# A graph layer on one core: edge tiles gathered once into a ring of 32, one accumulator, landings counted by SyncE

## The chip, the cores and the metric

The kernel runs on one core of a Trainium2 chip. The metric is the device time of one execution in microseconds (us), the median of several runs; lower is better. The engines are named as the profile names them: PE is TensorE (its weight loads are PEld), DVE is VectorE, ACT is ScalarE, POOL is GpSimd, SP is SyncE.

## The reference, cut to what matters

The layer takes 3125 nodes of 256 features and 53,125 directed edges `src`, `dst`. Three parts are summed: a graph convolution, a linear-attention block with a small feed-forward net (FFN), and, on the result, a mixture of eight experts. The change is in the convolution alone:

```python
xn = _layernorm(x, axis=-1)
deg = segment_sum(ones, src, N)
w = dinv_sqrt[src] * dinv_sqrt[dst]
h = segment_sum(w[:, None] * xn[dst], src, num_segments=N)   # the change is in how this sum is formed
h = h @ W + b
gnn = where(h >= 0, h, 0.2 * h)
x = x + gnn + mix(xn)          # mix: attention and FFN
x = x + moe(_layernorm(x))     # two of eight experts for each node
```

All tensors are float32. 

## The kernel before

The 3125 nodes are `NT` = 25 tiles (blocks) of 128 rows. Ahead of the edge stage DVE sorts the edges by `src`, PE counts degrees, and PE, ACT and POOL run the first attention pass (pass 1) for all 25 node tiles. A table `y_table` in HBM receives the normalized rows, already scaled by `dinv`.

The sorted edges form `ET` = 416 tiles of 128 edges. The sum is formed in `STEPS` = 440 steps, since a tile whose edges straddle two blocks is used for both: step s uses tile t and block s - t, so that each step moves either the tile or the block on by one. `path`, a row in SBUF, holds the tile number of each step; SP writes it through HBM (L1433, L1435). Steps are handled in 55 groups of `R` = 8. One step is this:

- ACT copies the tile's column of 128 row numbers from `dst_i` into `idx_g` (`indices`, L1159).
- POOL issues an indirect DMA that gathers those 128 rows of `y_table`, 128 KB, into one of 16 buffers, `rows_of[half][u]` (`gathers`, L1331). It waits for the index, and for the step 16 earlier to have been summed. The first 16 gathers are written out; the others stand in a loop of 16.
- DVE builds a 128x128 matrix `hot` that says which edge belongs to which row of the block (`make_hots`, L526).
- PE multiplies `hot` by the rows into an eighth of four PSUM banks (`edge_steps`, L944). For every even step it waits until DVE has added what stood in that bank.
- DVE adds the product to the block's rows of h (`sum_rows`, L533): even steps to `h_all`, odd ones to `h_odd`. It starts a group of adds once all eight of its steps are summed (`summed`), and an add waits for the add two back (`added`).

A group's work is woven into other work: groups 0 to 24 with the second attention pass (`pass2`), the next 27 with the FFN (`ffn_front`, `ffn_back`, staggered by a tile), the last three stand alone. In DVE's queue a tile of pass 2 is: adds of group t-1, the tile's own arithmetic, hots of group t+1. A tile of the FFN is: the next tile's normalization (L560), adds, the bias and statistics (L624, L549, L546), hots. On PE a tile is its matmuls and then the eight steps. Ahead of an add group and a hot group DVE loads eight tile numbers into registers (`group_at`, L517).

After the last add comes the combine stage, tile by tile: ACT scales `h_all` and `h_odd` by `dinv` (L1206), PE transposes and adds both by four matmuls against the identity (L1009) and applies `W`; POOL (L1358, L1360, L1363) and DVE put the parts together. Then follow the router and the experts, which the change leaves alone.

`h_odd` is zeroed by POOL (L1324) after pass 1 and ahead of the first gather. The POOL line for gathers of the expert stage, used below for comparison, is L1377; it is written out without a loop and reads its row numbers from a column of a resident tile.

Of the kernel before, what the change touches and what calls it, by code (L numbers as in the profile page):

```python
# [41 lines left out]
def gps_layer(nc, x, src, dst, gnn_w, gnn_b, wqkv_t, ln1_g, ln1_b, w1_t, b1, w2_t, b2, ln2_g, ln2_b,  # L42
# [38 lines left out]
    with ExitStack() as ctx:  # L81
# [58 lines left out]
        h_odd = carve(arena_b, at, NT * D)  # L140
# [5 lines left out]
        odd = H_AT - R * D - R * P  # L146
        rows_odd = [carve(arena_b, odd + u * D, D) for u in range(R)]
        hot_odd = [carve(arena_b, odd + R * D + u * P, P) for u in range(R)]
        assert NT * D + SC + NT * D <= odd
# [14 lines left out]
        rows_of, hot_of = (rows_g, rows_odd), (hot_g, hot_odd)  # L164
# [39 lines left out]
        idx_g = sb("idx_g", [P, 2 * R], I32)  # L204
# [71 lines left out]
        idx_ready = sem("idx_ready"); gathered = sems("gathered", 2 * R)  # L276
# [19 lines left out]
        def bank(k):  # L296
            return ps[:, k, :]
# [50 lines left out]
        def _(dve):  # L348
# [176 lines left out]

            def make_hots(g, half):  # L526

                at_tile, at_block = group_at(g)
                for u in range(R):
                    V.tensor_scalar(hot_of[half][u], iota[:, 0:P], block_at[:, ds(at_block[u], 1)],  # L530
                                    src_f[:, ds(at_tile[u], 1)], ALU.add, ALU.is_equal).then_inc(hot_ready, 1)

            def sum_rows(g):  # L533
                at_block = group_at(g)[1]
                for u in range(R):
                    if u == 0:
                        dve.wait_ge(summed, g * R + R)
                    if u > 1 or i_is_late(g):
                        dve.wait_ge(added, g * R + (u - 1))
                    block_h = (h_all, h_odd)[u % 2][:, ds(at_block[u] * D, D)]  # L540
                    V.tensor_tensor(block_h, block_h, step_sum(u), ALU.add).then_inc(added, 1)  # L541
# [27 lines left out]
            def pass2(i, b, t, tail):  # L569
                if i_is_late(t):  # L570
                    sum_rows(t - 1)
# [20 lines left out]
                make_hots(t + 1, 1 - b)  # L592
# [4 lines left out]
            dve.wait_ge(s_hzero, 3)  # L597
            dve.wait_ge(s_ytab, 32)
            make_hots(0, 0)
            node_tiles(dve, pass2)  # L600
            sum_rows(FF - 3)
            make_hots(FF - 1, 0)
# [9 lines left out]
            def ffn_front(i, b, t, tail):  # L612
                dve.wait_ge(a_tp[b], i)
                normed(work[b][1], tile_of(xn_all, t), t).then_inc(a_x1[b], 1)
                if not i_is_late(t):
                    sum_rows(FF - 2)
                    make_hots(FF, 1)
# [14 lines left out]
            for g in range(FF + NT, GROUPS):  # L632
                sum_rows(g - 1)
                if g + 1 < GROUPS:
                    make_hots(g + 1, (g + 1) % 2)
# [211 lines left out]
        def _(pe):  # L847
# [95 lines left out]

            def edge_steps(turn, half):  # L944
                g = turn * 2 + half
                for u in range(R):
                    pe.wait_ge(gathered[half * R + u], 16 * (turn + 1))
# [3 lines left out]
                    T.matmul(step_sum(u), hot_of[half][u], rows_of[half][u], start=True,  # L951
# [163 lines left out]
        def _(act):  # L1115
# [40 lines left out]
            act.wait_ge(s_prow, 16)  # L1156
            tiles = [act.alloc_register(f"act_tile{u}") for u in range(R)]

            def indices(turn, half):  # L1159

                g = turn * 2 + half
                act.reg_load(tiles, path[0:1, ds(g * R, R)])
                for u in range(R):
                    t = act.snap(tiles[u], min_val=0, max_val=ET - 1)
                    if i_is_late(turn):
                        act.wait_ge(gathered[half * R + u], 16 * turn)
                    A.activation(idx_g[:, half * R + u:half * R + u + 1], dst_i[:, ds(t, 1)],  # L1167
                                 ACT.Copy).then_inc(idx_ready, 1)

            indices(0, 0)  # L1170

            def pass2(i, b, t, tail):
# [4 lines left out]
                indices(i + b, 1 - b)  # L1177

            node_tiles(act, pass2)
            indices(FF // 2, 0)  # L1180
            indices(FF // 2, 1)

            def ffn(i, b, t, tail):
# [10 lines left out]
                indices(i + (FF // 2 + 1), b)  # L1194
# [3 lines left out]
            for g in range(FF + NT + 1, GROUPS):  # L1198
                indices(g // 2, g % 2)
# [3 lines left out]
            def combine_front(i, b, t, tail):  # L1203
                act.wait_ge(c_tp[b], i)
                for h, to in ((h_all, exp_k[b]), (h_odd, exp_q[b])):
                    A.activation(to, h[:, ds(t * D, D)], ACT.Copy, scale=dinv[:, ds(t, 1)]).then_inc(c_sc[b], 1)  # L1206
# [51 lines left out]
        def _(pool):  # L1258
# [68 lines left out]
            zero_reg = pool.alloc_register("gather_zero")  # L1327
            bound = pool.alloc_register("gather_bound")
            pool.reg_mov(zero_reg, 0)

            def gathers(turn, half):  # L1331
                g = turn * 2 + half
                for u in range(R):
                    pool.wait_ge(idx_ready, g * R + u + 1)
                    if i_is_late(turn):
                        pool.wait_ge(summed, g * R + (u + 1 - 2 * R))
                    pool.reg_add(bound, zero_reg, NP_ - 1)
                    at = half * R + u
                    G.indirect_dma_start(out=rows_of[half][u], out_offset=None, in_=y_table,  # L1339
                                         in_offset=bass.IndirectOffsetOnAxis(ap=idx_g[:, at:at + 1], axis=0),  # L1340
                                         bounds_check=bound, oob_is_err=True).then_inc(gathered[at], 16)

            def two_groups(i):
                gathers(i, 0)
                gathers(i, 1)

            repeat(pool, GROUPS // 2, two_groups)
            gathers(GROUPS // 2, 0)

# [51 lines left out]
        def _(sp):  # L1401
# [34 lines left out]

            def load_x(i, b, t, tail):
# [61 lines left out]
```

## Time and profile before

| | |
|---|---|
| median of 3 runs | 1469.15 us (1469.05 to 1471.81) |
| span of the profiled execution | 1469.6 us, taken as that execution's own time |
| first and last gather start (L1339) | 297.29 and 877.00 us |
| last add of h ends | 884.9 us |
| busy over the span | PE 76%, DVE 61%, POOL 53%, ACT 28% |
| in 297 to 878 us | PE 74%, DVE 67%, POOL 77%, ACT 23%, DMA 35% |

The page lists busy time by engine, a strip of 40 slices, DMA queues, the chain of work that ended last and the costliest groups of instructions. A group's row gives line, engine, operation, `out<-in`, count, then total busy us and mean ns of one, and behind the second bar the idle time of the engine just before them with what ended it. A timeline row gives start, duration, engine, line, operation, count, and in brackets the idle time before it with its releaser. Rows of one line that follow closely are merged: "x8" over 2.82 us is eight instructions in that time. A matmul of float32 shows as two passes, so one step is x2.

### The profile page before, as it was taken

What the parts mean: (1) busy time and instruction counts of PE and PEld (TensorE: products, weight loads), DVE (VectorE), ACT (ScalarE), POOL (GpSimd) and SP (SyncE); (2) the same over time, 40 slices, a digit from 0 to 9 for tenths busy, and PEclk for the clock granted to TensorE, in tenths of its full rate; (3) what the DMA queues carried; (4) which work ended last, traced back from release to release, by engine and by line L of the source; (5) the groups of instructions that cost most, each with busy time, mean ns of one, the idle gap of its engine ahead of it and who ended that gap; (6) DMA issues with size and microseconds to landing.
All of it is one profiled execution on the core that took longest, in us unless ns stands there. A gap on an engine that the chain in (4) does not pass through costs nothing.

```text
span 1469.6 us, 24883 instructions
## 1 busy us (share of the span) xinstructions
PE 1122.0 (76%) x5733; PEld 893.6 (61%) x5734; DVE 898.1 (61%) x2426; ACT 406.5 (28%) x1394; POOL 782.6 (53%) x758
## 2 busy tenths in 40 slices
PE   0496768367676777777777768971799999999994
PEld 0495545234343434556556537771699999999994
DVE  7765788656777676666766747888444444444441
ACT  0003556121111112223222205523233333333331
POOL 5002555477777777777777766800244444444431
PEclk9999788666878777987888968955799999999997
DMA  6000010133333333333333332379222222222223
GB/s 164 0 1 1 1 58 0 32 87 100 99 99 98 100 100 101 100 99 99 99 99 100 100 94 75 98 233 314 59 36 36 36 36 37 39 36 38 38 36 102
DMA packets 78776, 113.27 MB, mean 77 GB/s; under 512 B 27373, under 2 KB 60369, under 8 KB 78546
## 3 DMA queue, kind: packets, MB, share of 16 engines
q0 software_dynamic: 31872, 72.62, 20.1%
q1 hardware_dynamic: 46866, 40.22, 8.9%
q8 instruction: 15, 0.25, 0.1%
q14 instruction: 23, 0.19, 0.0%
HBM read 95.26 MB, written 20.74 MB: 79 GB/s over the span
## 4 chain that ended last, share of the span: by engine, by line
PE 50%; DVE 19%; POOL 10%; issue 9%; DMA 7%; DVEq 2%; ACT 2%; POOLq 1%; ACTq 0%; SPq 0%
PE ps L1074 14%; PE ps L1083 13%; POOL arena_w L1339 4%; PE ps L856 4%; PE ps L951 4%; DVE arena_b L381 3%; POOL arena_b L1339 3%; PE ps L977 3%; DVE arena_b L382 3%; PE ps L863 3%; DMA arena_w<-y_table,idx_g 3%; PE ps L883 2%; DMA arena_b<-y_table,idx_g 2%; PE ps L987 2%; DVE arena_b L541 2%
## 5 line engine op out<-in xcount | busy, mean ns | idle before, releaser
L1339 POOL DMA_INDIRECT arena_w<-y_table,idx_g x224 | 227.8, 1017 | 84.1 <-issue 38.4
L1339 POOL DMA_INDIRECT arena_b<-y_table,idx_g x216 | 219.2, 1015 | 65.8 <-issue 35.0
L1387 POOL DMA_INDIRECT x_rows<-arena_w,token_of x56 | 108.8, 1944 | 228.8 <-DVE arena_w L819 217.4
L541 DVE TENSOR_TENSOR arena_b<-arena_b,ps 128x256 f32 (+1 forms) x440 | 154.7, 418 | 106.1 <-PE ps L951 90.1
L1074 PEld LDWEIGHTS ps<-arena_w,arena_b 128*128 128x128 f32 x1792 | 210.8, 193 | 2.8
L1074 PE MATMUL ps<-arena_w,arena_b 128*128 128x128 f32 x1792 | 211.0, 276 | 0.0
L951 PE MATMUL ps<-arena_w 128*128 128x256 f32 x448 | 161.3, 481 | 58.6 <-DMA arena_w<-y_table,idx_g 37.0
L1083 PE MATMUL ps<-arena_b,arena_w 128*128 x896 | 202.5, 379 | 0.0
L1246 ACT ACTIVATE arena_w<-ps,arena_b 128x128 f32<-128x128 f32 x448 | 128.0, 369 | 268.7 <-PE ps L1074 268.7
L951 PE MATMUL ps<-arena_b 128*128 128x256 f32 x432 | 156.0, 487 | 51.9 <-DMA arena_b<-y_table,idx_g 28.4
L1167 ACT ACTIVATE idx_g<-arena_a 128x1 int32 x440 | 85.8, 203 | 364.2 <-DMA arena_w<-y_table,idx_g 170.7
L1083 PEld LDWEIGHTS ps<-arena_b,arena_w 128*128 128x128 f32 x896 | 166.0, 190 | 20.3
L951 PEld LDWEIGHTS ps<-arena_w 128*128 128x128 f32 x448 | 87.9, 224 | 125.5 <-DVE arena_b L530 47.3
L951 PEld LDWEIGHTS ps<-arena_b 128*128 128x128 f32 x432 | 88.7, 231 | 114.9 <-DVE arena_w L530 35.0
L814 DVE TENSOR_TENSOR arena_w<-ps,arena_w 128x256 f32<-128x256 f32 x56 | 23.8, 425 | 149.5 <-PE ps L1083 149.5
L1377 POOL DMA_INDIRECT arena_w<-x_rows,token_of x56 | 60.3, 1077 | 100.5 <-DMA x_rows<-prob 80.6
L856 PE MATMUL ps<-arena_a 125*64 125x50 bf16 x425 | 62.6, 328 | 55.6 <-DVE arena_a L439 55.6
L856 PEld LDWEIGHTS ps<-arena_a 125*64 125x64 bf16 x425 | 62.4, 252 | 55.3 <-DVE arena_a L439 55.3
L549 DVE TENSOR_SCALAR arena_b<-arena_a 128x2048 f32 x56 | 69.3, 1238 | 39.0 <-issue 32.3
L530 DVE TENSOR_SCALAR arena_w<-arena_b,block_at,arena_a 128x128 f32<-128x128 f32 x224 | 72.7, 365 | 31.6 <-issue 30.3
L863 PE MATMUL ps<-ident,arena_w 128*128 128x128 f32 x262 | 61.5, 322 | 37.4 <-DVE arena_w L560 17.9
L530 DVE TENSOR_SCALAR arena_b<-arena_b,block_at,arena_a 128x128 f32<-128x128 f32 x216 | 69.9, 369 | 18.7 <-issue 18.4
(218 smaller groups left out, 1578.3 us busy)
## 6 DMA issues: line engine op xcount, KB each, us to landing
arena_b<-in_L_ffn_W SPq DMA_DIRECT2D x1, 8192.0 KB, 27.4
arena_a<-in_L_ffn_W SPq DMA_DIRECT2D x1, 8192.0 KB, 23.2
arena_w<-y_table,idx_g POOLq DMA_INDIRECT x224, 2.8
x_rows<-arena_w SPq DMA_DIRECT2D x27, 128.0 KB, 1.7
arena_b<-y_table,idx_g POOLq DMA_INDIRECT x216, 2.8
x_rows<-arena_b SPq DMA_DIRECT2D x1, 3200.0 KB, 21.3
out_x<-x_rows SPq DMA_DIRECT2D x1, 3125.0 KB, 11.8
arena_b<-in_x SPq DMA_DIRECT2D x1, 3072.0 KB
```

Of the source, the lines that this page charges most:

```text
L530: V.tensor_scalar(hot_of[half][u], iota[:, 0:P], block_at[:, ds(at_block[u], 1)], src_f[:, ds(at_tile[u], 1)], ALU.add, ALU.is_equal).then ...
L541: V.tensor_tensor(block_h, block_h, step_sum(u), ALU.add).then_inc(added, 1)
L549: return V.tensor_scalar(out_, in_, 1.0, None, ALU.mult)
L856: last = T.matmul(bank(7)[0:LO, 0:HI], lo[:, :, j], hi[:, :, j], start=(c == 0 and j == 0), stop=(c == NCH - 1 and j == CH - 1))
L863: last = T.transpose(dst[:, k * P:(k + 1) * P], rows(k), ident[:, :])
L951: T.matmul(step_sum(u), hot_of[half][u], rows_of[half][u], start=True, stop=True).then_inc(summed, 1)
L1074: last = T.matmul(bank(2 * b + s)[:, f * P:(f + 1) * P], w1_now[b][:, at:at + P], xeT[b][:, k * P:(k + 1) * P], start=(k == 0), stop=(k == ...
L1083: last = T.matmul(bank(6 + b)[:, 0:D], hidT[b][:, k * P:(k + 1) * P], w2_all[:, ds(e * (FC * D) + k * D, D)], start=(k == 0), stop=(k == F ...
L1167: A.activation(idx_g[:, half * R + u:half * R + u + 1], dst_i[:, ds(t, 1)], ACT.Copy).then_inc(idx_ready, 1)
L1246: A.activation(hidT[b][:, c * P:(c + 1) * P], bank(2 * b + s)[:, f * P:(f + 1) * P], ACT.Gelu, bias=b1_all[:, ds(e * FC + c, 1)]).then_inc ...
L1339: G.indirect_dma_start(out=rows_of[half][u], out_offset=None, in_=y_table, in_offset=bass.IndirectOffsetOnAxis(ap=idx_g[:, at:at + 1], axi ...
L1387: G.indirect_dma_start(out=x2_rows, out_offset=bass.IndirectOffsetOnAxis(ap=token_of[:, t:t + 1], axis=0), in_=yt[b], in_offset=None, boun ...
```

## The change

- The 416 tiles are gathered once each, into a ring of 32 buffers: tile j goes to slot j mod 32. The 416 gathers are written out without a loop. They take their row numbers from the column of `dst_i`; `idx_g` and ACT's copies are gone.
- POOL waits for landings in every fourth gather from the 17th on (at most 16 may be out), and from tile 32 on until step j - 8 is summed (`summed` at least j - 7), by when every step of tile j - 32 is done.
- SP turns the 16 landing semaphores into one count in order of tiles, `s_landed`, after it has issued the load of `path`.
- PE loads the group's tile numbers into registers, computes the slot's address and waits for `s_landed` to reach the tile's number plus one.
- `h_odd` and its memset are gone. Every add goes to `h_all` and waits for the add before it.
- DVE builds the hots of group g+2 in turn with the adds of group g (`sum_and_hots`): add, hot, add, hot. Hots of groups 0 and 1 are both made at the start. The last two groups of adds have no hots beside them.
- In combine ACT scales one array, and PE makes two transposes in place of four matmuls.

```diff
+            def make_hot(half, u, at_tile, at_block):
+                V.tensor_scalar(hot_of[half][u], iota[:, 0:P], block_at[:, ds(at_block, 1)],
+                                src_f[:, ds(at_tile, 1)], ALU.add, ALU.is_equal).then_inc(hot_ready, 1)
...
+            def add_step(g, u, at_block):
+                if u == 0:
+                    dve.wait_ge(summed, g * R + R)
+                if u or i_is_late(g):
+                    dve.wait_ge(added, g * R + u)
+                block_h = h_all[:, ds(at_block * D, D)]
+                V.tensor_tensor(block_h, block_h, step_sum(u), ALU.add).then_inc(added, 1)
...
+            def sum_and_hots(g, half):
+                at_block = group_at(g)[1]
+                next_tile, next_block = group_at(g + 2)
+                for u in range(R):
+                    add_step(g, u, at_block[u])
+                    make_hot(half, u, next_tile[u], next_block[u])
...
             def pass2(i, b, t, tail):
                 if i_is_late(t):
-                    sum_rows(t - 1)
+                    sum_and_hots(t - 1, 1 - b)
...
-                make_hots(t + 1, 1 - b)
...
             def ffn_back(i, b, t, tail):
-                sum_rows(t + (FF - 1))
+                sum_and_hots(t + (FF - 1), b)
...
-                make_hots(t + (FF + 1), b)
...
             def edge_steps(turn, half):
                 g = turn * 2 + half
+                pe.reg_load(tiles, path[0:1, ds(g * R, R)])
                 for u in range(R):
-                    pe.wait_ge(gathered[half * R + u], 16 * (turn + 1))
+                    t = pe.snap(tiles[u], min_val=0, max_val=ET - 1)
+                    slot = nc.s_assert_within(pe.snap((t & (RING - 1)) * D), 0, (RING - 1) * D)
                     pe.wait_ge(hot_ready, g * R + u + 1)
                     if u % 2 == 0 and i_is_late(g):
                         pe.wait_ge(added, g * R + (u + 2 - R))
-                    T.matmul(step_sum(u), hot_of[half][u], rows_of[half][u], start=True,
+                    pe.wait_ge(s_landed, pe.snap((t & 511) + 1, min_val=1, max_val=ET))
+                    T.matmul(step_sum(u), hot_of[half][u], ring[:, ds(slot, D)], start=True,
                              stop=True).then_inc(summed, 1)
...
             def combine_front(i, b, t, tail):
-                pe.wait_ge(c_sc[b], 2 * (i + 1))
+                pe.wait_ge(c_sc[b], i + 1)
                 pe.wait_ge(c_T[b], i)
-                for k in range(KC):
-                    for h in (exp_k[b], exp_q[b]):
-                        last = T.matmul(bank(b)[:, k * P:(k + 1) * P], h[:, k * P:(k + 1) * P], ident[:, :],
-                                        start=(h is exp_k[b]), stop=(h is exp_q[b]))
-                last.then_inc(c_tp[b], 1)
+                turn2(bank(b), lambda k: exp_k[b][:, k * P:(k + 1) * P], c_tp[b])
...
-            G.memset(h_odd, 0.0).then_inc(s_hzero, 1)
             pool.wait_ge(s_moe0, 48)
             pool.wait_ge(m_kv[0], 1)
...
+            for j in range(ET):
+                if j % 4 == 0 and j >= 2 * R:
+                    pool.wait_ge(s_landed, j + 4 - 2 * R)
+                if j >= RING:
+                    pool.wait_ge(summed, j - RING + NT)
+                G.indirect_dma_start(out=ring[:, (j % RING) * D:(j % RING + 1) * D], out_offset=None, in_=y_table,
+                                     in_offset=bass.IndirectOffsetOnAxis(ap=dst_i[:, j:j + 1], axis=0),
+                                     bounds_check=NP_ - 1, oob_is_err=True).then_inc(gathered[j % (2 * R)], 16)
...
             sp.dma_start(path[:, :], path_dram).then_inc(s_prow, 16)
+            for j in range(ET):
+                sp.wait_ge(gathered[j % (2 * R)], 16 * (j // (2 * R) + 1))
+                sp.sem_inc(s_landed, 1)
```

## Rows read from the trace of the kernel before

**Rows 1.** The page's costliest groups: POOL's gathers, to either set of buffers.
```profile
L1339 POOL DMA_INDIRECT arena_w<-y_table,idx_g x224 | 227.8, 1017 | 84.1 <-issue 38.4
L1339 POOL DMA_INDIRECT arena_b<-y_table,idx_g x216 | 219.2, 1015 | 65.8 <-issue 35.0
```
**Rows 2.** Timeline of POOL: memset, first gathers, one beside hots, the last, the next work.
```profile
275.68 5.43 POOL L1324 MEMSET arena_b<- 128x6400 f32 x1 [1.80 <-DVE arena_a L494]
297.29 1.29 POOL L1339 DMA_INDIRECT arena_w<-y_table,idx_g  x1 [16.18 <-ACT idx_g L1167]
...
528.74 1.01 POOL L1339 DMA_INDIRECT arena_b<-y_table,idx_g  x1 [0.30 <-PE ps L951]
...
877.00 1.01 POOL L1339 DMA_INDIRECT arena_w<-y_table,idx_g  x1 [0.30 <-issue]
...
884.94 0.39 POOL L1351 IOTA arena_b<- 128x128 f32 x1 [6.93 <-DVE arena_b L541]
```
**Rows 3.** Timeline of POOL in the expert stage: two gathers written out in a row.
```profile
1037.14 1.50 POOL L1377 DMA_INDIRECT arena_w<-x_rows,token_of  x1 [80.62 <-DMA x_rows<-prob]
1038.94 1.02 POOL L1377 DMA_INDIRECT arena_w<-x_rows,token_of  x1 [0.30 <-issue]
```
**Rows 4.** Timeline at the start of the edge stage: the path row, the first two hot groups.
```profile
293.48 0.24 SPq L1435 DMA_DIRECT2D path<-path_dram  x1
296.63 2.20 DVE L530 TENSOR_SCALAR arena_w<-arena_b,block_at,arena_a 128x128 f32<-128x128 f32 x8 [11.62 <-issue]
...
301.64 2.15 DVE L530 TENSOR_SCALAR arena_b<-arena_b,block_at,arena_a 128x128 f32<-128x128 f32 x8 [0.49 <-issue]
```
**Rows 5.** Timeline of DVE's adds and hots, one turn of the loop of pass 2.
```profile
522.20 2.82 DVE L541 TENSOR_TENSOR arena_b<-arena_b,ps 128x256 f32 x8 [1.64 <-PE ps L951]
527.93 2.81 DVE L530 TENSOR_SCALAR arena_w<-arena_b,block_at,arena_a 128x128 f32<-128x128 f32 x8 [0.70 <-issue]
533.18 2.83 DVE L541 TENSOR_TENSOR arena_b<-arena_b,ps 128x256 f32 x8 [2.44 <-PE ps L951]
```
**Rows 6.** Timeline of two tiles of the FFN, DVE and PE.
```profile
702.29 0.41 DVE L560 TENSOR_SCALAR arena_w<-arena_b,mv,rstd 128x256 f32 x1
702.76 0.44 PE L863 MATMUL ps<-ident,arena_w 128*128 128x128 f32 x2 [0.97 <-DVE arena_w L560]
703.58 2.83 DVE L541 TENSOR_TENSOR arena_b<-arena_b,ps 128x256 f32 x8 [0.87 <-issue]
706.40 2.75 PE L951 MATMUL ps<-arena_w 128*128 128x256 f32 x12
...
712.02 0.43 PE L863 MATMUL ps<-ident,arena_w 128*128 128x128 f32 x2 [0.42 <-DVE arena_w L560]
717.77 4.46 PE L951 MATMUL ps<-arena_b 128*128 128x256 f32 x16
718.02 0.42 DVE L624 TENSOR_TENSOR arena_w<-ps,arena_w 128x256 f32<-128x256 f32 x1 [2.43 <-PE ps L987]
```
**Rows 7.** Timeline of DVE: add groups, the first and last of ten in a row.
```profile
639.69 2.83 DVE L541 TENSOR_TENSOR arena_b<-arena_b,ps 128x256 f32 x8 [0.87 <-issue]
...
733.17 2.83 DVE L541 TENSOR_TENSOR arena_b<-arena_b,ps 128x256 f32 x8 [0.88 <-PE ps L951]
```
**Rows 8.** Waits in 300 to 560 us: total us, times, longest; DVE on itself.
```profile
DVE arena_w L588 <- DVE arena_w L580: 3.5, 22, 0.2
```
**Rows 9.** Timeline of the combine stage: its start, and two turns of POOL and PE.
```profile
884.90 1.70 ACT L1206 ACTIVATE arena_a<-arena_b,dinv 128x256 f32<-128x256 f32 x4 [25.95 <-DVE arena_b L541]
885.91 3.75 PE L1009 MATMUL ps<-ident,arena_a 128*128 128x128 f32 x16 [4.03 <-issue]
...
901.74 1.05 PE L1009 MATMUL ps<-ident,arena_a 128*128 128x128 f32 x8
902.54 0.73 POOL L1358 TENSOR_TENSOR arena_w<-arena_w 128x256 f32<-128x256 f32 x1 [0.23 <-DVE arena_w L560]
...
905.16 0.72 POOL L1358 TENSOR_TENSOR arena_w<-arena_w 128x256 f32<-128x256 f32 x1 [0.23 <-DVE arena_w L560]
```

More of the change, by code:

```diff
@@ L138, in gps_layer @@
         iota = carve(arena_b, at, SC); at += SC
-        h_odd = carve(arena_b, at, NT * D)
+        RING = 32
+        ring = carve(arena_b, at, RING * D)
         rows_s = [carve(arena_b, at + b * SC, SC) for b in range(2)]; at += 2 * SC
@@ L145, in gps_layer @@
         H_AT = E * FC * D + E * F - NT * D
[L146 to L149, printed above, removed]
+        odd = H_AT - R * P
+        hot_odd = [carve(arena_b, odd + u * P, P) for u in range(R)]
+        assert NT * D + SC + RING * D <= odd and RING & (RING - 1) == 0 and RING > NT
         iota_lo = carve(arena_b, at, LO_F, BF16)
@@ L529, in make_hots @@
                 for u in range(R):
-                    V.tensor_scalar(hot_of[half][u], iota[:, 0:P], block_at[:, ds(at_block[u], 1)],
-                                    src_f[:, ds(at_tile[u], 1)], ALU.add, ALU.is_equal).then_inc(hot_ready, 1)
+                    make_hot(half, u, at_tile[u], at_block[u])
+            def add_step(g, u, at_block):
[5 more added lines that the diff above has]
+                V.tensor_tensor(block_h, block_h, step_sum(u), ALU.add).then_inc(added, 1)
             def sum_rows(g):
@@ L535, in sum_rows @@
                 for u in range(R):
[L536 to L541, printed above, removed]
+                    add_step(g, u, at_block[u])
[3 more added lines that the diff above has]
+                for u in range(R):
+                    add_step(g, u, at_block[u])
+                    make_hot(half, u, next_tile[u], next_block[u])
             def moments(c, rows, t):
@@ L596, in _ @@
             dve.wait_ge(s_prow, 16)
-            dve.wait_ge(s_hzero, 3)
+            dve.wait_ge(s_hzero, 2)
             dve.wait_ge(s_ytab, 32)
             make_hots(0, 0)
+            make_hots(1, 1)
             node_tiles(dve, pass2)
-            sum_rows(FF - 3)
-            make_hots(FF - 1, 0)
+            sum_and_hots(FF - 3, 0)
             base[0] += NT * per
@@ L632, in _ @@
             for g in range(FF + NT, GROUPS):
-                sum_rows(g - 1)
                 if g + 1 < GROUPS:
-                    make_hots(g + 1, (g + 1) % 2)
+                    sum_and_hots(g - 1, (g + 1) % 2)
+                else:
+                    sum_rows(g - 1)
                 if g == FF + NT:
@@ L941, in _ @@
             pe.wait_ge(s_reps, 4 * 16)
+            pe.wait_ge(s_prow, 16)
+            tiles = [pe.alloc_register(f"pe_tile{u}") for u in range(R)]
             def edge_steps(turn, half):
                 g = turn * 2 + half
+                pe.reg_load(tiles, path[0:1, ds(g * R, R)])
                 for u in range(R):
-                    pe.wait_ge(gathered[half * R + u], 16 * (turn + 1))
+                    t = pe.snap(tiles[u], min_val=0, max_val=ET - 1)
+                    slot = nc.s_assert_within(pe.snap((t & (RING - 1)) * D), 0, (RING - 1) * D)
                     pe.wait_ge(hot_ready, g * R + u + 1)
@@ L1153, in _ @@
             staggered(act, pass1_front, pass1_back, peel=True)
[L1156 to L1170, printed above, removed]
             def pass2(i, b, t, tail):
@@ L1204, in combine_front @@
                 act.wait_ge(c_tp[b], i)
-                for h, to in ((h_all, exp_k[b]), (h_odd, exp_q[b])):
-                    A.activation(to, h[:, ds(t * D, D)], ACT.Copy, scale=dinv[:, ds(t, 1)]).then_inc(c_sc[b], 1)
+                A.activation(exp_k[b], h_all[:, ds(t * D, D)], ACT.Copy, scale=dinv[:, ds(t, 1)]).then_inc(c_sc[b], 1)
             def fifth(b, count):
@@ L1323, in _ @@
             pool.wait_ge(s_path, 1)
-            G.memset(h_odd, 0.0).then_inc(s_hzero, 1)
             pool.wait_ge(s_moe0, 48)
             pool.wait_ge(m_kv[0], 1)
[L1327 to L1348, printed above, removed]
+            for j in range(ET):
[6 more added lines that the diff above has]
+                                     bounds_check=NP_ - 1, oob_is_err=True).then_inc(gathered[j % (2 * R)], 16)
             pool.wait_ge(added, STEPS)
```

14 lines of the change are left out of this document (3 added, 11 removed).

## The prediction

> **What bounds the kernel now.** I read the strip and the list of costliest groups first, then POOL's timeline through the edge stage, then DVE's and PE's timelines in each half of it, and the combine stage last. In the list the gathers stand on top: 440 of them, 1.02 us each, with 149.9 us of idle time before them [rows 1]. Of that, 16.2 us stand before the first; the rest is a constant: nearly every gather starts 0.30 us after the one before it ended, whatever releaser is named [rows 2]. From the first start to the last are 877.00 - 297.29 = 579.7 us over 439 intervals, 1.3205 us each. So POOL never waits in the edge stage; it issues back to back, and the stage lasts as long as 440 gathers. The chain of waits spreads over PE, DMA and DVE there, because each gather is used soon after it lands.
>
> The second view is how near the others are. In a stretch of the FFN half, nine add groups take 733.17 - 639.69 = 93.48 us, 10.39 us each [rows 7], against 8 x 1.3205 = 10.56 for POOL. PE and DVE there run at their own pace, only 2% faster than POOL. That is the weak point of any gain on POOL.
>
> **The change part by part.** The sum is made against the profiled execution's 1469.6 us; the median of the runs, 1469.15, is 0.45 lower, and I subtract that at the end.
>
> *Fewer gathers.* Is an interval still 1.32 us? The instruction is of the same form. The 0.30 us between two does not come from the loop or from registers: the first 16, written out, show it, and so do the expert stage's, written out with a resident column of row numbers [rows 2, 3]. I keep 1.32. From below it could only lose the 0.30 (1.02); from above the nearest row is 1.50 + 0.30 for a first one [rows 3], not a steady one. The gathers carry 24 x 1.32 = 31.7 us less.
>
> *An earlier start.* The memset of h_odd started at 275.68, released by DVE's tile keys, and the first gather followed only at 297.29, after the path row and ACT's index [rows 2]. Now dst_i is enough, so gather 0 can start at about 275.7. Sixteen go out by 275.7 + 16 x 1.32 = 296.8; then a landing count is needed, which SP begins to give after issuing the path load at 293.48 + 0.24 [rows 4], in time. Tile 31 is out at 317.9. Tile 32 waits for 25 summed steps, the first of group 3. When is that? Hots start at 296.6 as before, two groups of 2.2 us and 0.5 between, to 301.5; the first tile's own arithmetic takes 2.2 (next paragraph), and three DVE turns of about 9.6 us, of which the last needs only its first two adds, give about 327 (324 to 331 with turns of 8.9 to 10.5). POOL thus stands still some 9 us, and of 21.6 us of head start about 12 are kept. Then 384 intervals: last gather at 327 + 384 x 1.32 = 834 (831 to 838).
>
> *DVE's turn.* Before, in pass 2: adds 2.82, own arithmetic 527.93 - 0.70 - 525.02 = 2.2, register loads 0.70, hots 2.81, then a wait of 2.44 [rows 5]. The interleaving keeps the instructions: 8 x 0.35 + 8 x 0.35 = 5.6. An add now waits for the previous add, but a hot of 0.35 stands between. The two register loads stand together, 0.87 + 0.70 = 1.6 [rows 5, 6], up to 2.4 if what the instruction before them covered (0.41 each) comes to light. A turn is 5.6 + 2.2 + 1.6 = 9.4, up to 10.2. POOL, with 416 gathers for 440 steps, needs 10.56 x 416/440 = 9.98 for a group. So DVE and POOL are about level, and I let POOL lead.
>
> *PE in the FFN.* What goes is the wait of L624 on PE (2.43 in one of two tiles [rows 6]), because hots now fill that time, and the hots that PE waited for late in a turn, since they are made a group ahead. What is late next: DVE 0.41 + 1.6 + 5.6 + about 1.2 (L624 and what follows) + 0.4 = 9.2, or 10.0 with the longer loads; PE from its transposes at 712.02 to the last step's end, 717.77 + 4.46 = 722.2, is 10.2 in the slow tile, and less than 9.2 in the fast one (706.40 - 702.76 = 3.6 to its first step, against 5.75) [rows 6]. Mean 9.2 to 10.2. Against POOL's 9.98 that is level again.
>
> *PE's registers.* A step gains a slot address, a wait value and perhaps a bounds check. The trace has no such step. The nearest row is DVE's hots: 2.81 in the loop, 2.15 where the group is fixed [rows 4, 5], so 0.08 us for a few register operations. Bounds: nothing, if PE's queue runs ahead, to 0.3 a step if there are several such. PE did 16 passes in 4.46, so 0.56 a step [rows 6]; with 0.08 to 0.3 it is 0.64 to 0.86, mostly beside the adds (0.70 apart) that gate its pairs. I take 0, and keep the other end for a rival.
>
> *SP's count* stands behind nothing but the path load, and nothing of SP's is queued behind it until the last add. A wait and an increment against 1.32 us per landing keep up; I take 0.1 to 0.2 us per landing, which counts only at the end, 0.2.
>
> *The end.* Before, the last gather's start is 884.94 - 877.00 = 7.9 us ahead of the next stage [rows 2]. The last adds have no hots between: the trace shows a dependent DVE pair 0.16 us apart (3.5 us in 22) [rows 8], so an add is 0.42 + 0.16 instead of 0.35, 8 x 0.23 = 1.8 more. The end is at 834 + 7.9 + 1.8 + 0.2 = 844. With DVE, PE and POOL level, some of each one's slack is lost to the others, at the two places above all where DVE computes the means (5 us); I add 3: 847, against 884.9, so 37.9 us less.
>
> The Trainium skill ("VectorE: DVE Perf Modes", The DRAIN you can't avoid) holds that a semaphore on each of a row of Vector operations costs nothing extra; by it the 1.8 us would be 0 and the time 1.8 lower. The dependent pair in [rows 8] speaks for a cost.
>
> *Hots beside gathers.* A gather that starts amid hots takes 1.01 us, as any other [rows 2, 5]. The hots are spread over more of a turn now, but are as many. I take no cost; rival F prices the other case. The Trainium skill ("SBUF — State Buffer", SBUF: two separate sides) warns that a Vector operation in a mode with two ports locks GpSimd out while it writes descriptors. The trace shows no such hold beside the hots of the kernel before.
>
> *Combine.* PE's 1.05 us a tile for L1009 becomes half, but a turn of POOL is 905.16 - 902.54 = 2.62 and PE's is no longer [rows 9], so POOL and DVE keep the pace: nothing there. At the start ACT's four scalings (1.70) and PE's 16 passes (3.75) halve; 0 to 2.4 us, I take 1.5.
>
> **Sum.** 1469.6 - 37.9 - 1.5 = 1430.2; less 0.45, 1430.
>
> **The rivals.**
> *A, PE and DVE bind.* If the FFN half stays at the 10.39 us of [rows 7] and pass 2 at 10.2, 24 x 10.2 + 25 x 10.39 = 505, with the start at 303, six groups at 7.5 alone and twice 5 for the means: 303 + 505 + 45 + 10 = 863. Time 1469.1 - 22 - 1.5 = 1446. For it: they were within 2% of POOL. Against it: the stalls named above go.
> *B, the ring holds POOL back.* A gather follows its slot's step by 8 steps at first, and the distance to its use is 7 steps plus the block, where it was 16. If in the first ten groups POOL loses a landing of 2.8 us each, +28: 1458. Against it: 7 steps are 9 us, and a landing with its issue about 4.
> *C, PE's registers, the slower end.* At the end of the FFN matmuls PE has about 7 us of a turn left for 8 steps. From 0.9 to 1.0 us a step on, that is 0.4 more than now, PE passes 10.5 us a turn and the change loses. At 1.25 us a turn is 13: 25 x 2.6 = 65 for the FFN half alone, so about 1495 to 1500.
> *D, a shorter interval.* If gathers written out come closer than 1.32, PE and DVE bind at 9.2 to 9.6: the end at 830 to 838, 1412 to 1421.
> *E, it doesn't start early.* If the first gather still comes at 297, the 12 us kept are lost: 1442.
> *F, hots hold the gathers.* If each hot held POOL for its 0.27 us, POOL would lose 2.2 us a turn, 55 x 2.2 = 121: 1551. The gather amid hots [rows 2] speaks against it.
>
> **How the numbers follow.** Forecast (1421 to 1439) 0.48, A 0.20, B 0.10, D 0.10, E 0.04, C 0.07, F 0.01. About 0.2% (3 us) is what a measurement can tell from no change; B and C have edges there. Faster 0.88, same 0.04, slower 0.08. The range for 8 in 10 reaches D's middle and most of A and B: 1416 to 1454.
>
> **What would show it.** Right: 416 gathers at 1.32, the first at about 276, a stop near 318 to 327, few stops after it, the last near 834; add groups some 10 us apart; no wait of L624. Wrong: POOL idle before gathers through the FFN half, released by PE (A or B, B if early); PE's steps over 0.9 us apart with issue ahead of them (C); an interval other than 1.32 (D).

## The result, and the profile after

After: 1445.3 us, the median of four runs (1444.18 to 1446.08), beside 1469.97 of the kernel before in the same session. The ratio is 0.9827, 95% interval 0.9814 to 0.9841: 24.7 us faster. The forecast was 1430. The time lies in the range, but 15 us of the forecast gain are missing, and the trace shows the loss in one place.

**The edge stage did a little better than forecast.** POOL's timeline in the profiled execution (span 1443.3 us), in the columns of [rows 2]:

```profile
273.68 1.29 POOL L1321 DMA_INDIRECT arena_b<-y_table,arena_a  x1 [2.65 <-DVE arena_a L493]
...
314.82 1.01 POOL L1321 DMA_INDIRECT arena_b<-y_table,arena_a  x1 [0.30 <-issue]
323.83 1.01 POOL L1321 DMA_INDIRECT arena_b<-y_table,arena_a  x1 [8.00 <-PE ps L967]
325.14 1.01 POOL L1321 DMA_INDIRECT arena_b<-y_table,arena_a  x1 [0.30 <-issue]
...
829.90 1.01 POOL L1321 DMA_INDIRECT arena_b<-y_table,arena_a  x1 [0.31 <-issue]
839.57 0.39 POOL L1326 IOTA arena_b<- 128x128 f32 x1 [8.66 <-DVE arena_b L540]
```

The first gather starts at 273.7, tile 31 goes out at 314.8, one stop of 8.0 us stands before tile 32, and from there 383 intervals take 829.90 - 323.83 = 506.1 us, 1.321 each. The page's group of the gathers, which answers to [rows 1], shows the same: 136.8 us idle in all, which is nearly the 8.0, the 2.65 before the first and 0.30 for each of the others.

```profile
L1321 POOL DMA_INDIRECT arena_b<-y_table,arena_a x416 | 423.1, 1017 | 136.8 <-issue 82.9
```

The IOTA that opens the next stage starts at 839.6, where [rows 2] have 884.9: 45.4 us earlier. Some 2 of them are not the change's: in this execution what stands ahead of the first gather ended 2 us earlier (273.68, where the memset of [rows 2] started at 275.68).

**The combine stage lost 20 us.** I take it from the IOTA's start to that of the last statistics row (25 aggregations, L555 before and L567 after). Before: 884.94 to 957.73, 72.8 us. After: 839.57 to 932.02, 92.5 us. The two statistics rows in DVE's timeline, first of before, then of after:

```profile
957.73 1.76 DVE L555 BATCH_NORM_AGGREGATE mv<-stats 128x2 f32<-128x6 f32 x25
```

```profile
932.02 1.76 DVE L567 BATCH_NORM_AGGREGATE mv<-stats 128x2 f32<-128x6 f32 x25
```

Busy time by stretch, first of before, then of after (columns: stretch, length, busy us and instructions of PE, PEld, DVE, ACT and POOL, granted clock, DMA share, GB/s):

```profile
886.00:890.00 4.00, 4.00 (x17) 3.77 (x18) 0.00 (x0) 2.08 (x6) 3.56 (x6) 0.50 0.23 61
890.00:955.00 65.00, 62.57 (x334) 48.20 (x333) 56.56 (x120) 34.69 (x93) 50.81 (x69) 1.00 0.30 93
```

```profile
841.00:927.00 86.00, 85.95 (x193) 50.94 (x192) 49.75 (x115) 26.12 (x72) 53.91 (x72) 0.50 0.23 71
```

Before, PE's granted clock was at 0.50 (1.2 GHz) on entry and at 1.00 (2.4 GHz) from 890 to 955 us. After, it stayed at 0.50 for nearly the whole stage (841 to 927 us). PE's timeline after, one tile and the first row of the next:

```profile
853.16 2.08 PE L1030 MATMUL ps<-arena_a 128*128 128x256 f32 x4
855.02 0.63 PE L873 MATMUL ps<-ident,arena_a 128*128 128x128 f32 x2
855.59 1.22 PE L1028 MATMUL ps<-arena_w,ones_m 1*128 1x256 f32 x2
856.74 2.08 PE L1030 MATMUL ps<-arena_a 128*128 128x256 f32 x4
```

A turn is 856.74 - 853.16 = 3.58 us, though PE does fewer passes than in the turn of 2.62 of [rows 9]: the four gate passes (L1030) alone take 2.08 us, where they took 1.13 before (L1019 there, in PE's timeline of before):

```profile
900.77 1.13 PE L1019 MATMUL ps<-arena_a 128*128 128x256 f32 x4
```

In the chain of waits from 840 to 925 us nothing is left but PE:

```profile
by line: PE ps L1030 55.1%; PE ps L1028 32.5%; PE ps L873 12.3%; issue 0.8%; ACT arena_a L1204 0.5%
```

From the last statistics row to the end the two kernels agree (511.9 us before, 511.3 after). So 45.4 - 19.7 + 0.6 = 26.3 us, the difference of the spans (1469.6 - 1443.3).

### The profile page after: what moved, and what is told of

It is laid out like the page before. It is cut to its first block, busy times and chain, and to the rows that moved or that the text cites. A ratio compares the mean times of both kernels' runs of the same rounds, so it can differ in the third digit from the quotient of the medians.

```text
span 1443.3 us, 24876 instructions
## 1 busy us (share of the span) xinstructions
PE 1107.0 (77%) x5583; PEld 880.8 (61%) x5584; DVE 870.1 (60%) x2426; ACT 310.6 (22%) x929; POOL 756.4 (52%) x733
## 3 DMA queue, kind: packets, MB, share of 16 engines
q0 software_dynamic: 30720, 69.47, 19.7%
## 4 chain that ended last, share of the span: by engine, by line
PE 57%; DVE 17%; DMA 9%; issue 7%; POOL 4%; DVEq 2%; ACT 1%; POOLq 0%; SPq 0%; ACTq 0%
PE ps L1085 14%; PE ps L1094 13%; DMA arena_b<-y_table,arena_a 9%; PE ps L967 7%; POOL arena_b L1321 4%; PE ps L866 4%; DVE arena_b L380 4%; PE ps L1030 3%; PE ps L873 3%; DVE arena_b L381 3%; DVE arena_b L540 2%; PE ps L993 2%; PE ps L1028 2%; PE ps L893 2%; PE ps L1003 1%
## 5 line engine op out<-in xcount | busy, mean ns | idle before, releaser
L1321 POOL DMA_INDIRECT arena_b<-y_table,arena_a x416 | 423.1, 1017 | 136.8 <-issue 82.9
L540 DVE TENSOR_TENSOR arena_b<-arena_b,ps 128x256 f32 (+1 forms) x440 | 183.0, 416 | 157.8 <-PE ps L967 136.9
L967 PE MATMUL ps<-arena_b,arena_w 128*128 x448 | 154.8, 484 | 62.7 <-SPq L1414 41.1
L1094 PE MATMUL ps<-arena_b,arena_w 128*128 x896 | 202.5, 379 | 0.0
L967 PE MATMUL ps<-arena_b 128*128 x432 | 146.0, 466 | 56.5 <-SPq L1414 35.2
L1094 PEld LDWEIGHTS ps<-arena_b,arena_w 128*128 128x128 f32 x896 | 166.0, 190 | 20.3
L967 PEld LDWEIGHTS ps<-arena_b,arena_w 128*128 128x128 f32 x448 | 96.5, 235 | 115.2 <-issue 102.1
L967 PEld LDWEIGHTS ps<-arena_b 128*128 128x128 f32 x432 | 82.3, 217 | 114.6 <-issue 107.8
L526 DVE TENSOR_SCALAR arena_w<-arena_b,block_at,arena_a 128x128 f32<-128x128 f32 x224 | 81.3, 367 | 13.7 <-issue 13.2
L526 DVE TENSOR_SCALAR arena_b<-arena_b,block_at,arena_a 128x128 f32<-128x128 f32 x216 | 77.7, 363 | 0.7 <-issue 0.7
L873 PE MATMUL ps<-ident,arena_w 128*128 128x128 f32 x262 | 61.8, 324 | 17.1 <-issue 14.1
L380 DVE TENSOR_TENSOR arena_b<-arena_b 128x256 f32<-128x256 f32 x136 | 68.7, 505 | 4.7
L381 DVE TENSOR_TENSOR arena_b<-arena_b 128x256 f32<-128x256 f32 x136 | 68.3, 502 | 0.0
## 6 DMA issues: line engine op xcount, KB each, us to landing
x_rows<-arena_b SPq DMA_DIRECT2D x1, 3200.0 KB, 21.2
```

Of the source, the lines that this page charges most:

```text
L380: V.tensor_tensor(o[:, :, 0, :], s[:, :, 0, :], s[:, :, 1, :], ALU.min).then_inc(s_sort, 1)
L381: V.tensor_tensor(o[:, :, 1, :], s[:, :, 0, :], s[:, :, 1, :], ALU.max).then_inc(s_sort, 1)
L873: last = T.transpose(dst[:, k * P:(k + 1) * P], rows(k), ident[:, :])
L967: T.matmul(step_sum(u), hot_of[half][u], ring[:, ds(slot, D)], start=True, stop=True).then_inc(summed, 1)
L1094: last = T.matmul(bank(6 + b)[:, 0:D], hidT[b][:, k * P:(k + 1) * P], w2_all[:, ds(e * (FC * D) + k * D, D)], start=(k == 0), stop=(k == F ...
L1321: G.indirect_dma_start(out=ring[:, (j % RING) * D:(j % RING + 1) * D], out_offset=None, in_=y_table, in_offset=bass.IndirectOffsetOnAxis(a ...
```

## The experiments

Line numbers differ a little from kernel to kernel. The stage of combine is always taken from the IOTA to the last statistics row of the profiled execution.

**The edit alone.** Is the loss in combine's matmuls, or in how the rest of the change enters the stage?

```diff
             def combine_front(i, b, t, tail):
...
-                for k in range(KC):
-
-                    for h in (exp_k[b], exp_q[b]):
-                        last = T.matmul(bank(b)[:, k * P:(k + 1) * P], h[:, k * P:(k + 1) * P], ident[:, :],
-                                        start=(h is exp_k[b]), stop=(h is exp_q[b]))
-                last.then_inc(c_tp[b], 1)
+                turn2(bank(b), lambda k: exp_k[b][:, k * P:(k + 1) * P], c_tp[b])
```

> The kernel before, with nothing of the change but combine's fewer matmuls: PE transposes only the scaled half with the even steps (two transposes in place of four matmuls a tile), so the odd steps' part of h is left out of the result. If the loss of after lies in this edit alone, it is here, too: clock 0.50 through the stage, PE's turn 3.6, the stage 91 to 94 us in place of 72.9, 1486 to 1492. If it takes the rest of the change (one accumulator, no second scaling on ACT, another entry), the stage stays at 71 to 75 us, 1467 to 1472.

Measured: 1489.42 us, ratio 1.0139 (1.012 to 1.0158). The stage ran from 882.79 to 975.87, 93.1 us. Its busy time by stretch has the clock at 0.50:

```profile
885.00:975.00 90.00, 88.84 (x197) 52.40 (x196) 51.66 (x121) 35.49 (x95) 53.07 (x73) 0.50 0.22 68
```

Fewer matmuls, with nothing else changed, make the kernel before 19.5 us slower. That is as much as the stage lost in after (19.7).

**The kind of matmul, their number, or the entry.** Four kernels ran together. Two ordinary matmuls in place of two transposes:

```diff
-                turn2(bank(b), lambda k: exp_k[b][:, k * P:(k + 1) * P], c_tp[b])
+                for k in range(KC):
+                    last = T.matmul(bank(b)[:, k * P:(k + 1) * P], exp_k[b][:, k * P:(k + 1) * P], ident[:, :],
+                                    start=True, stop=True)
+                last.then_inc(c_tp[b], 1)
```

> After, with combine's two transposes a tile made as two ordinary matmuls against the identity (4 passes). Theory K (the kind): transposes do not hold PE's clock up, ordinary matmuls do. Then the granted clock of the stage is above 0.9, a PE turn falls from 3.58 to about 2.3 us, POOL's 2.62 leads again, the stage lasts about 73 us in place of 92.5 and the time is 1424 to 1428. Rival M (the amount): half of the matmuls is too little work, of whatever kind. Then the clock stays near 0.50, the turn is 3.6 us or a little more (the passes of an ordinary matmul cost no less than a transpose) and the time is 1445 to 1455. Rival B (the entry): the clock is decided by the dense burst with which the stage begins; here that is half of the 16 passes and 3.75 us of before, so this run alone would be open.

The same with each matmul issued twice (`for _ in range(2)` around it):

> After, with each tile's transpose made as four ordinary matmuls against the identity (each of the two done twice, 8 passes, as many as the kernel before had; still one array and one scaling on ACT). K, M and B all expect the stage of the kernel before: granted clock above 0.9, a turn of 2.6 us, the stage 72 to 74 us, 1424 to 1428. If instead the clock stays at 0.50, the time was lost to something other than PE's matmuls, and all three fall.

The transposes kept, each issued twice:

> After, with each of combine's two transposes done twice (four transposes a tile). K: the clock stays at 0.50, since more of the same kind does not count; a turn grows from 3.58 by about 0.63 to 4.2 us, the stage by 16 us, 1459 to 1463. M: the clock rises as in the run with four ordinary matmuls, 1424 to 1432. B: the entry is eight transposes in some 2 us, too short, so low and 1459 to 1463 as K.

Combine as in after, with a burst ahead of it:

```diff
+            pe.wait_ge(a_out[0], HALF + 1)
+            for _ in range(12):
+                T.matmul(bank(2)[:, 0:P], ident[:, :], ident[:, :], start=True, stop=True)
             pe.wait_ge(added, STEPS)
             staggered(pe, combine_front, combine_back)
```

> After, with 12 ordinary matmuls of 128 columns on unused data ahead of the stage, in PE's idle time while DVE makes its last adds (about 834 to 840 us); combine itself as in after. B: the clock rises at the entry and then stays above 0.9 for the whole stage, 1424 to 1428. K and M: the clock is high for the first few turns at most and falls back to 0.50; the stage is shorter by a few us at most, 1441 to 1446.

Measured: two ordinary matmuls 1426.07 us (ratio 0.9708, 0.9686 to 0.9731); four 1427.65 (0.9709, 0.9692 to 0.9725); four transposes 1426.62 (0.9714, 0.9688 to 0.974); the burst 1445.53 (0.9834, 0.9817 to 0.985). The stage took 73.5, 72.6 and 71.6 us in the first three. Busy time by stretch of the kernel with two ordinary matmuls, behind its slow entry:

```profile
851.00:905.00 54.00, 45.96 (x213) 33.20 (x211) 48.02 (x102) 23.27 (x63) 45.29 (x61) 1.00 0.33 102
```

The same of the kernel with four transposes, on entry and then:

```profile
842.00:848.00 6.00, 5.34 (x17) 3.92 (x18) 0.67 (x3) 2.28 (x6) 4.73 (x7) 0.50 0.14 44
850.00:905.00 55.00, 46.82 (x219) 31.82 (x217) 49.11 (x105) 23.99 (x65) 46.27 (x63) 1.00 0.33 100
```

So the kind is not it: two more transposes a tile, and no more ordinary matmuls, brought the clock to 1.00. The Trainium skill ("TensorE: Matmul & The Clock Gate", Part 4: PE-mode transpose) says that a transpose does not count as PE being busy in the way a matmul does, and that the full clock does not engage for it. By that rule this kernel would have stayed at 0.50 and taken about 1460 (an estimate from after's turn and the longer row of transposes). It took 1426.62, and the measurement decides against the rule for this stage, whose gate matmuls run between the transposes.

The burst's profile belongs to its fastest run, 1436.5; the other four lie at 1444.6 to 1446.2. Its busy time by stretch shows the clock come up and go again:

```profile
842.00:860.00 18.00, 14.77 (x62) 9.45 (x62) 13.80 (x30) 9.56 (x26) 15.03 (x21) 1.00 0.28 88
860.00:870.00 10.00, 9.32 (x26) 5.71 (x24) 8.59 (x20) 3.24 (x9) 8.47 (x12) 0.61 0.35 105
870.00:920.00 50.00, 50.00 (x112) 29.39 (x110) 30.70 (x71) 14.49 (x40) 32.42 (x43) 0.50 0.23 71
```

In that execution the entry is not it either: after's matmuls did not hold a clock that they were given. Whether the clock rose in the other four, which were no faster than after, is not shown. What was left was the amount of work.

**Between two and four transposes.**

```diff
+                    for _ in range(1 + k):
+                        last = T.transpose(bank(b)[:, k * P:(k + 1) * P], exp_k[b][:, k * P:(k + 1) * P], ident[:, :])
```

> After, with three transposes a tile in combine (one of the two done twice). Two left the granted clock at 0.50 (1445 us), four brought it to 1.00 (1427). If PE's amount of work alone decides, the limit lies between: three either keep 0.50, with a turn of some 3.8 us and 1449 to 1452, or bring 1.00 and 1425 to 1428; a mixed outcome from run to run is possible too. If it were chance or the entry, the runs would scatter from 1425 to 1452 without order.

Measured: 1452.86 us (ratio 0.9871, 0.9849 to 0.9893), the stage 97.7 us. The stretch that holds nearly the whole stage has PE busy throughout and the clock still at 0.50, so PE's busy share in the profile does not tell which level is granted:

```profile
845.00:935.00 90.00, 90.00 (x214) 55.63 (x213) 48.73 (x115) 25.66 (x70) 52.16 (x72) 0.50 0.21 66
```

**A shorter turn at the low clock.** The bias matmul, two passes with one row of weights, is taken out.

```diff
-                T.matmul(bank(4 + b)[:, 0:D], ones_m[0:1, :], gb_r[0:1, :], start=True, stop=False)
                 for k in range(KC):
-                                    gw_sb[:, k * D:(k + 1) * D], start=False, stop=(k == KC - 1))
+                                    gw_sb[:, k * D:(k + 1) * D], start=(k == 0), stop=(k == KC - 1))
```

> After, without combine's bias matmul (two passes of one row, 1.15 us of PE's turn of 3.58; the bias is left out of the result). It asks whether the loss is PE's turn and nothing else. If so, a turn at 1.2 GHz is 3.58 - 1.15 = 2.43 us, under POOL's 2.62; POOL leads again although the granted clock stays at 0.50, the stage lasts about 73 us and the time is 1425 to 1429. If the low clock (or what goes with it) slows the stage in another way too, or the waits between PE and ACT come to light in the shorter turn, the stage stays over 78 us, 1431 to 1445.

Measured: 1423.32 us (ratio 0.9689, 0.9673 to 0.9705), the stage 69.6 us. Two things follow. The loss goes through PE's turn: in the turns that ran at 0.50 the gate passes took their long time (1.95 us), and still the next tile came 2.62 us later, POOL's pace, with PE idle before it (PE's timeline):

```profile
874.15 1.95 PE L1029 MATMUL ps<-arena_a 128*128 128x256 f32 x4 [1.30 <-DVE arena_w L667]
875.89 0.64 PE L873 MATMUL ps<-ident,arena_a 128*128 128x128 f32 x2
876.77 1.54 PE L1029 MATMUL ps<-arena_a 128*128 128x256 f32 x4 [0.24 <-DVE arena_w L667]
```

Three starts of the same line at 884.63, 887.25 and 889.88 us are 2.62 apart as well, with the clock at 0.50 from 885 to 890. So in those turns the low clock cost nothing. They are few, and that is the second thing, which I had not expected: with less work still, the clock came up for most of the stage, as busy time by stretch shows.

```profile
841.00:846.00 5.00, 4.95 (x15) 3.58 (x14) 1.58 (x4) 2.20 (x6) 3.86 (x6) 0.50 0.17 52
846.00:905.00 59.00, 37.83 (x137) 26.44 (x135) 53.75 (x114) 24.60 (x67) 49.74 (x67) 0.85 0.32 100
```

So my theory of the amount fell as well, at least as a count of passes. Side by side, passes as the rows count them (an ordinary float32 matmul is two, a transpose one):

| combine, passes of a tile | PE's turn at 0.50 | clock after the entry | stage, us | time, us |
|---|---|---|---|---|
| before: 8 ordinary + 2 of one row + 4 gate | left within 5 us | 1.00 | 72.8 | 1469.97 |
| after: 2 transposes + 2 + 4 | 3.58 | 0.50 | 92.5 | 1445.3 |
| 3 transposes + 2 + 4 | 3.79 | 0.50 | 97.7 | 1452.86 |
| 4 transposes + 2 + 4 | left in the second turn | 1.00 | 71.6 | 1426.62 |
| 4 ordinary + 2 + 4 | 4.01, two turns | 1.00 | 73.5 | 1426.07 |
| 8 ordinary + 2 + 4 | left within 5 us | 1.00 | 72.6 | 1427.65 |
| 2 transposes + 0 + 4 | 2.62, with PE idle | 0.85, mixed | 69.6 | 1423.32 |

Adding passes of the transposing kind and taking away the one-row passes both raised the clock; adding a single transpose did not. Neither the number of passes nor PE's busy share puts these rows in order. What does was not found, and it stays open. One rival was left untested: that the one-row passes keep the clock down. No run added them to a combine whose clock had come up.

**The edge stage, step by step.** These three stand on the kernel with two ordinary matmuls (1426.07 us, last gather at 829.20), so that combine does not cover the effect. They ran in a later session, in which the kernel before was 1.1 us slower (1471.48 against 1470.37). First, no early start:

```diff
+            pool.wait_ge(s_prow, 16)
             for j in range(ET):
```

> The kernel with two ordinary matmuls a tile in combine (1426 us), and POOL's first gather held until the path row has landed (it landed at 294 us in after, where gather 0 started at 273.7). My forecast kept 12 us of the head start: so 1437 to 1440, first gather at 295, no stop at tile 32, last gather near 843. Rival: PE and DVE set the pace from the first group on, and the early start is worth nothing: 1426 to 1429.

Measured: 1442.99 us (ratio 0.9802, 0.978 to 0.9824), 16.9 us more and past my 1437 to 1440. The first gather starts at 293.96, no stop is left at tile 32, and the last comes at 843.03, 13.8 us later than with the early start. Most of the other 3 us is combine's: its clock came up after four slow turns in place of two, and the stage took 76.3 us, 2.8 more. POOL's timeline:

```profile
293.96 1.29 POOL L1325 DMA_INDIRECT arena_b<-y_table,arena_a  x1 [21.21 <-DMA path<-path_dram]
...
843.03 1.01 POOL L1325 DMA_INDIRECT arena_b<-y_table,arena_a  x1 [0.30 <-issue]
```

Second, 25 gathers more:

```diff
+                if j % 16 == 8 and 24 <= j:
+                    n = j // 16 - 1
...
+                    G.indirect_dma_start(out=rows_g[2 + n % 6], out_offset=None, in_=y_table,
+                                         in_offset=bass.IndirectOffsetOnAxis(ap=dst_i[:, j:j + 1], axis=0),
+                                         bounds_check=NP_ - 1, oob_is_err=True).then_inc(extra[n % 6], 16)
```

> The kernel with two ordinary matmuls a tile in combine (1426 us), with 25 more gathers between the others, of rows that nobody uses, into buffers of their own. If POOL bounds the edge stage at 1.32 us for each gather, as I held, they cost 25 x 1.32 = 33 us: 1457 to 1460. If PE and DVE bind (rival A) POOL has time to spare and they cost less than 15: below 1441.

Measured: 1464.04 us (ratio 0.9943, 0.9925 to 0.9961), 38.0 us more, where I had 33. The first gather came 2.0 us later than in the kernel beside it, the last at 863.48, 34.3 later: 32.3 us for 25 gathers. The rest is combine's again, 77.7 us against 73.5. So each gather costs the stage its whole 1.3 us. The last, in POOL's timeline:

```profile
863.48 1.01 POOL L1324 DMA_INDIRECT arena_b<-y_table,arena_a  x1 [0.30 <-issue]
```

Third, half of the gathers:

```diff
-            for j in range(ET):
+            for j in range(0, ET, 2):
...
-                    slot = nc.s_assert_within(pe.snap((t & (RING - 1)) * D), 0, (RING - 1) * D)
+                    slot = nc.s_assert_within(pe.snap((t & (RING - 2)) * D), 0, (RING - 1) * D)
```

> The kernel with two ordinary matmuls a tile in combine (1426 us), with only every second tile gathered (the steps of an odd tile use the rows of the even one before it, so h is another sum); PE's, DVE's and SP's instructions are as many as before. It shows the pace of PE and DVE alone. By my turns of 9.2 to 9.6 us against POOL's 9.98 the edge stage gets 8 to 25 us shorter: 1401 to 1418. By rival A (10.2 to 10.4 us a turn, with POOL hidden behind them) nothing changes: 1423 to 1429.

SP's waits for the odd tiles are left out, too. Measured: 1366.45 us (ratio 0.9288, 0.927 to 0.9306), 59.6 us less, far beyond my 8 to 25. Now POOL waits for PE, and the tiles of the FFN follow each other much faster than I had worked out; DVE's bias rows (L634) of nine tiles, first and last in its timeline:

```profile
642.15 0.42 DVE L634 TENSOR_TENSOR arena_w<-ps,arena_w 128x256 f32<-128x256 f32 x1
...
708.08 0.42 DVE L634 TENSOR_TENSOR arena_w<-ps,arena_w 128x256 f32<-128x256 f32 x1
```

That is 65.93 / 8 = 8.24 us a turn, where POOL's pace for all gathers is 9.98. One thing in it is not only POOL's: in this run PE was granted 1.00 from 600 to 700 us, in the kernel beside it 0.86 (busy time by stretch, first of this run, then of that kernel), so 8.24 is a turn at the higher clock.

```profile
600.00:700.00 100.00, 85.81 (x413) 58.51 (x413) 76.24 (x244) 17.18 (x48) 49.36 (x50) 1.00 0.22 63
```

```profile
600.00:700.00 100.00, 79.03 (x341) 59.60 (x340) 63.66 (x203) 14.35 (x40) 76.84 (x77) 0.86 0.35 100
```

**A warm entry, and the router's stage.** The two ordinary matmuls together with the burst:

> The kernel with two ordinary matmuls a tile in combine (1426 us), and 12 matmuls on unused data in PE's idle time ahead of the stage. Alone those 12 raised the granted clock for some 20 us, and two ordinary matmuls alone brought it to 1.00 only about 10 us after the entry, with turns of 4.0 us until then. Theory (amount of work raises and holds the clock): at 1.00 from the entry on, two or three slow turns of 4.0 become 2.6, the stage about 70 us, 1421 to 1425. Rival: the burst collides with the last steps or the first scalings, or the clock falls in between: 1426 or more.

Measured: 1424.63 us (ratio 0.9693, 0.9679 to 0.9708), the stage 70.8 us. It beats the burst alone (1445.53). From the two matmuls without the burst (0.9686 to 0.9731) it is not told apart.

The same with a burst of 24 and doubled transposes in the router's stage:

> The same, and in the router's stage, too, 24 matmuls on unused data while PE waits for the statistics (some 10 us), and its two transposes a tile done twice. Before and after have the granted clock at 0.50 in that stage, PE busy 100% with a turn of 1.17 us, DVE about 1.0. If the clock comes up there, DVE sets a turn of 1.0 and the stage gets 3 to 6 us shorter than in the run beside it: 1416 to 1421. If it does not, the doubled transposes add 25 x 0.43 = 11 us: 1432 to 1436.

Measured: 1437.34 us (ratio 0.979, 0.9766 to 0.9814): a miss. The stage's first doubled transposes, at 919.73 us, took 0.65 us, the next, at 920.70, 1.07: the clock was back at 0.50 by then (0.50 from 925 to 930). The doubled transposes then made a turn 941.48 - 939.88 = 1.60 us, 0.43 more than 1.17 (PE's timeline).

```profile
939.88 1.09 PE L1042 MATMUL ps<-ident,arena_w 128*128 128x128 f32 x4
940.76 0.86 PE L1049 MATMUL ps<-wr_sb,arena_a 128*128 128x8 f32 x4
941.48 1.09 PE L1042 MATMUL ps<-ident,arena_w 128*128 128x128 f32 x4
```

More passes are no cure by themselves.

## Why the prediction was right or wrong

The time lies in the range because of luck: it came out as rival A priced it (1446), but A is not what happened. POOL set the pace of the edge stage, as forecast, and the time was lost behind it.

- *POOL bounds, the interval stays 1.32.* Right: 1.321 over 383 intervals, 1.29 for each of 25 added ones. D's shorter interval did not come.
- *The early start.* Right: tile 32 at 323.8 (forecast 327), a stop of 8.0 (9). It is worth 13.8 us (12). E falls, and so does B: after that stop every interval is 1.32.
- *DVE's turn, 9.4.* Right within 0.3 in the first turns of pass 2: the add groups start 9.1 us apart (312.05, first of seven, to 366.84, with six turns between). DVE's timeline of one turn has adds and hots in turn as forecast, and the register loads ahead of the next adds:

```profile
339.36 0.42 DVE L540 TENSOR_TENSOR arena_b<-arena_b,ps 128x256 f32 x1 [1.73 <-PE ps L967]
339.70 0.36 DVE L526 TENSOR_SCALAR arena_w<-arena_b,block_at,arena_a 128x128 f32<-128x128 f32 x1
...
348.71 0.42 DVE L540 TENSOR_TENSOR arena_b<-arena_b,ps 128x256 f32 x1 [2.15 <-issue]
```

- *The FFN's turn, 9.2 to 10.2.* Too long: 8.24 with POOL out of the way and PE's clock at 1.00. How much of the difference is the clock's was not measured. The level race that I feared, and the 3 us added for it, were not there: from tile 32 on POOL loses nothing to PE or DVE, and 25 gathers more cost their whole price. A falls. The wait of L624 on PE is nearly gone, as forecast: 27.5 us in 18 waits before (560 to 780 us), 3.4 in 5 after (L634).
- *PE's registers.* Nothing, as taken: sixteen passes in 3.62 us, 0.45 a step, with the granted clock at 1.00. The 0.56 that I read in [rows 6] stood at a mean clock of 0.82 (718 to 722 us); the row to compare is the other one there, twelve passes in 2.75 us, 0.46 a step at 1.00. C falls. PE's short waits are for landings, not for its own registers (PE's timeline in the FFN half):

```profile
690.13 3.62 PE L967 MATMUL ps<-arena_b,arena_w 128*128 x16
...
699.64 0.69 PE L967 MATMUL ps<-arena_b 128*128 x2 [0.53 <-SPq L1414]
```

  What of that wait is SP's counting was not measured alone, and no run shows the 0.2 us that the forecast gave it; the end as a whole (below) came 0.2 shorter.
- *Hots beside gathers.* No cost: the gathers' mean is 1017 ns, as in [rows 1]. F falls.
- *The end.* Forecast 7.9 + 1.8 + 0.2 = 9.9 from the last gather to the next stage, measured 9.67. The last adds start 0.66 apart, where I had 0.58. Each shows a gap of 0.24 released by the add before it, so the wait costs, as taken. The rule weighed in the prediction, of the Trainium skill ("VectorE: DVE Perf Modes", The DRAIN you can't avoid), is about setting a semaphore on each of a row of operations. It does not reach this case: the adds of [rows 5] set one each as well and follow 0.35 apart, and what is new here is that each add waits for the one right before it. DVE's timeline:

```profile
835.31 0.42 DVE L540 TENSOR_TENSOR arena_b<-arena_b,ps 128x256 f32 x1 [0.24 <-DVE arena_b L540]
835.97 0.42 DVE L540 TENSOR_TENSOR arena_b<-arena_b,ps 128x256 f32 x1 [0.24 <-DVE arena_b L540]
```

- *Combine: "so POOL and DVE keep the pace: nothing there".* This is the step that failed. I took the durations of [rows 9], a stretch where PE was granted 1.00, and asked only whether less work would be shorter. (The work fell by more than the half that I wrote: L1009 has eight passes a tile in [rows 9], the transposes after show two, L873.) The removal changed the clock under the work that stayed: 3.58 us a turn, and the stage 19.7 us longer where I had it 1.5 shorter. Why the clock stays at 0.50 with this work is open.

In numbers: the edge stage ended 7.4 us earlier than forecast (839.6 against 847: 4 by the last gather, 3 by the term for the level race), combine was 21.2 us over, and the rest 0.6 shorter: 1430.2 - 7.4 + 21.2 - 0.6 = 1443.4, the span but for 0.1. With the clock kept up, the change's own gain shows: 1426.1, 4 us under the forecast.

## What to carry to other kernels

A duration of PE holds only for the clock at which it was read. Where an edit takes matmuls out of a stage, look up the granted clock of that stage before and ask what the turn would be at the other level; here 3.58 us at 1.2 GHz passed POOL's 2.62, and that took back 20 of 45 us. Where the trace shows an engine with no idle time but its constant gap, as POOL here, count its instructions and trust the product. Its neighbours may have more room than the turns seen beside it suggest: with half of the gathers the FFN's turn was 8.24 us, where I had worked out 9.2 to 10.2, and PE's clock was another, too.

## What the hardware showed that I had not expected

PE at 100% busy in the profile ran 86 us on end at 1.2 GHz, in after, and 90 us with three transposes a tile. Four transposes brought it to 2.4 GHz; without the one-row passes it was there for most of the stage (0.85 in the mean). The time from the stage's entry to the higher clock also differs between executions of the same combine: two slow turns of 4.0 us in one profile, four in another, which alone moves a time by 3 us.
